# Third of four graph layers: a filled buffer, four predicated choices and a leaky step on ScalarE

**Profiler page.** The page is one execution under the profiler, slowest core; times in us unless marked ns, Lnnn a source line. Parts: engine busy times, 40 slices in busy tenths (PEclk is TensorE's granted clock), DMA queues, the critical chain, the costliest instruction groups (busy, mean ns, idle before and its releaser), DMA issues.

```text
span 984.9 us, 20770 instructions
## 1 busy us (share of the span) xinstructions
PE 859.3 (87%) x6148; PEld 671.8 (68%) x6148; DVE 805.4 (82%) x2348; ACT 753.0 (76%) x1685; POOL 652.9 (66%) x1012
## 2 busy tenths in 40 slices
PE   3799999999898987499997988998999999868887
PEld 1566667677666665378786767776777776757786
DVE  2688888888888876599995589999999999868884
ACT  1788889999888985699998576566666666289995
POOL 2125556546455555999998776777687687359995
PEclk9999999999999999799999899999999999979999
DMA  9776667777666561343441211121131130001112
GB/s 162 100 109 98 98 101 122 117 129 114 97 97 98 87 86 23 49 71 54 66 65 24 43 22 22 23 44 23 22 44 22 23 44 0 2 0 34 33 44 65
DMA packets 56894, 61.00 MB, mean 62 GB/s; under 512 B 3024, under 2 KB 44112, under 8 KB 56784
## 3 DMA queue, kind: packets, MB, share of 16 engines
q1 hardware_dynamic: 31440, 34.52, 21.0%
q0 software_dynamic: 25344, 25.17, 18.3%
HBM read 55.48 MB, written 4.19 MB: 61 GB/s over the span
## 4 chain that ended last, share of the span: by engine, by line
PE 58%; DVE 15%; issue 12%; ACT 9%; POOL 4%; DMA 2%; DVEq 0%; SPq 0%; ACTq 0%; POOLq 0%
PE gat_psO L1027 9%; PE att_psT L526 8%; PE kinds_psO L1328 6%; PE kinds_psS L1295 5%; PE kinds_psS L1297 5%; PE kinds_psS L1296 4%; DVE att_score L318 4%; PE gat_psT L984 3%; PE att_psO L542 3%; PE att_psS L511 2%; DVE kinds_not_first L1179 2%; DVE kinds_chosen L1147 2%; PE gat_psR L1000 2%; ACT att_prob L437 2%; PE gat_psW L1005 2%
## 5 line engine op out<-in xcount | busy, mean ns | idle before, releaser
L437 ACT ACTIVATE att_prob<-att_score,att_low 128x512 f32<-128x512 f32 x256 | 182.5, 717 | 37.7 <-DVE att_low L318 37.7
L318 DVE CUSTOM_DVE_ANT_0 att_score<-att_psS,att_away 128x512 f32<-128x512 f32 x256 | 167.7, 679 | 28.0 <-PE att_psS L511 16.3
L526 PE MATMUL att_psT<-all_kept,att_prob 128*128 128x128 f32 x1024 | 147.2, 276 | 9.7 <-DVE att_probT L328 7.8
L526 PEld LDWEIGHTS att_psT<-all_kept,att_prob 128*128 128x128 f32 x1024 | 121.0, 142 | 49.6 <-ACT att_prob L437 23.0
L1147 DVE COPY_PREDICATED kinds_chosen<-kinds_is_kind,kinds_psS 128x256 f32<-128x256 uint16 x384 | 136.5, 440 | 17.0 <-PE kinds_psS L1297 15.7
L446 ACT ACTIVATE att_probT<-att_psT 128x512 f32<-128x512 f32 x192 | 109.0, 586 | 9.6 <-PE att_psT L526 9.3
L1295 PE MATMUL kinds_psS<-kinds_hhi,kinds_ahi 128*128 128x512 f32 x256 | 115.9, 453 | 0.0
L511 PE MATMUL att_psS<-att_ks,att_qs 96*128 96x512 f32 x256 | 97.5, 455 | 20.5 <-issue 12.5
L1195 ACT ACTIVATE kinds_chosen<-kinds_psS 128x512 f32<-128x512 f32 x64 | 38.3, 598 | 83.8 <-PE kinds_psS L1301 83.8
L1297 PE MATMUL kinds_psS<-kinds_hhi,kinds_alo 128*128 128x512 f32 x256 | 101.7, 397 | 0.0
L1296 PE MATMUL kinds_psS<-kinds_hlo,kinds_ahi 128*128 128x512 f32 x256 | 100.5, 393 | 0.0
(11 more groups left out here) (135 smaller groups left out, 2204.7 us busy)
## 6 DMA issues: line engine op xcount, KB each, us to landing
all_adj<-in_adj POOLq DMA_DIRECT2D x48, 512.0 KB, 5.7
att_qs<-att_qhi SPq DMA_DIRECT2D x32, 256.0 KB, 6.9
att_ks<-att_khi SPq DMA_DIRECT2D x32, 256.0 KB, 7.4
all_x<-in_x SPq DMA_DIRECT2D x16, 256.0 KB, 9.4
att_qs<-att_qlo SPq DMA_DIRECT2D x16, 256.0 KB, 8.7
att_ks<-att_klo SPq DMA_DIRECT2D x16, 256.0 KB, 9.5
out<-all_x SPq DMA_DIRECT2D x16, 256.0 KB, 2.3
all_first<-in_first SPq DMA_DIRECT2D x1, 322.5 KB, 3.2
```

What stands on the lines that cost most here:

```text
L318: nc.vector.tensor_tensor_reduce(score[:, hd, :], psS[:, hd, :], away[:, b.par, nt * NODES:(nt + 1) * NODES], 1.0, FAR, ALU.add, ALU.min, ...
L437: nc.scalar.activation(prob[:, g % 2, hd, :], score[:, hd, :], ACT.Exp, bias=low[:, g % 2, hd:hd + 1], scale=-1.0, accum_out=total[:, b.pa ...
L526: last = nc.tensor.transpose(psT[:, hd % 2, mt, :], prob[:, g % 2, hd, mt * P:(mt + 1) * P], c["ident"])
```

**Timings so far.**

- median of 3 runs: 986.36 us (985.34 to 987.87)
- the profiled execution: 986.73 us, span 984.9 us
- PE busy: 859.3 us, 87%
- DVE busy: 805.4 us, 82%
- ACT busy: 753.0 us, 76%
- POOL busy: 652.9 us, 66%
- chain that ended last: PE 58%, DVE 15%, issue 12%, ACT 9%, POOL 4%, DMA 2%
- mean granted TensorE clock: 0.974 of full speed
- 50 to 370 us (first layer, 320 us): PE 296.1, DVE 269.2, ACT 284.7, POOL 167.2 us busy
- 700 to 900 us (third layer, then the fourth): PE 177.2, DVE 178.0, ACT 129.1, POOL 138.2 us busy

**Task.**

```python
h = hidden
def e_of(a):
    return _leaky(jnp.einsum('bid,bjd->bij', h * a[:, 0], h))     # slope 0.2
e0, e1, e2, e3 = (e_of(a0), e_of(a1), e_of(a2), e_of(a3))
alpha = jnp.where(adj == 1, e0, neg_inf)
alpha = jnp.where(adj == 2, e1, alpha)
alpha = jnp.where(adj == 3, e2, alpha)
alpha = jnp.where(adj == 4, e3, alpha)
alpha = jax.nn.sigmoid(alpha)
return jnp.einsum('bij,bjd->bid', alpha, h) + bias
```

**Change tried.** In the third layer ScalarE fills `chosen` with -BIG from a constant tile instead of copying the first kind into it. VectorE makes a fourth mask, makes the masks in two halves (of two tiles each) after the choices of the step, and writes all four kinds under masks. `not_first` and its matmul go. The leaky step is a Prelu on ScalarE from `chosen` into `alpha`, and the sigmoid then works in place on `alpha`. The order of all engines in the layer is changed, as are some orders where layers meet. In the first layer the order of instructions on DVE, ACT, PE and POOL is changed, with the same instructions.

```diff
     def on_dve(dve):
+        def kinds_of(b, half):
+            if b.n == 0 and half == 0:
+                nc.vector.memset(minus_big[:], -BIG).then_inc(s["big_ready"], 1)
+            cols = slice(half * 2 * NODES, (half + 1) * 2 * NODES)
+            code = codes[:, bass.ds((b.n * TILES + 2 * half) * NODES, 2 * NODES)]
+            dve.wait_ge(s["adjT_ready"], 4 * b.n + 2 * half + 2)
+            if b.n >= 1:
+                dve.wait_ge(s["score_taken"], 8 * (4 * (b.n - 1) + 2 * half + 2))
+            for kind in range(1, KINDS + 1):
+                last = nc.vector.tensor_scalar(is_kind[:, kind - 1, cols], code, float(kind), None, ALU.is_equal)
+            last.then_inc(s["kinds_ready"], 1)
...
-            for kind in range(2, KINDS + 1):
+            for kind in range(1, KINDS + 1):
                 for i in range(2):
...
-                    nc.vector.copy_predicated(chosen[:, t % 2, halves[i]], is_kind[:, kind - 2, cols[i]],
+                    nc.vector.copy_predicated(chosen[:, t % 2, halves[i]], is_kind[:, kind - 1, cols[i]],
                                               psS[kind - 1][:, halves[i]]).then_inc(s["score_taken"], 1)
-            dve.wait_ge(s["score_taken"], 6 * u + 6)
-            if due(u - 1):
-                dve.wait_ge(s["alpha_ready"], u - 1)
-            nc.vector.scalar_tensor_tensor(out=leaky[:, t % 2, :], in0=chosen[:, t % 2, :], scalar=SLOPE,
-                                           in1=chosen[:, t % 2, :], op0=ALU.mult,
-                                           op1=ALU.max).then_inc(s["leaky_ready"], 1)
...
-                nc.vector.tensor_scalar(not_first[:, b1.par, :], code, 1.0, -BIG, ALU.not_equal,
-                                        ALU.mult).then_inc(s["not_first_ready"], 1)
-                for kind in range(2, KINDS + 1):
-                    last = nc.vector.tensor_scalar(is_kind[:, kind - 2, :], code, float(kind), None, ALU.is_equal)
-                last.then_inc(s["kinds_ready"], 1)
+            if b1:
+                kinds_of(b1, 0)
+            if b1:
+                kinds_of(b1, 1)
...
     def on_act(act):
-        def take_first(b, t):
+        def fill(b, t):
...
-            nc.scalar.activation(chosen[:, t % 2, :], psS[0][:], ACT.Copy).then_inc(s["first_taken"], 1)
+            nc.scalar.activation(chosen[:, t % 2, :], minus_big[:], ACT.Copy).then_inc(s["filled"], 1)
...
+        def rises(b, t):
...
+            act.wait_ge(s["score_taken"], 8 * (4 * b.n + t + 1))
             if due(b.n - 1):
                 act.wait_ge(s["pv_done"], b.n - 1)
-            nc.scalar.activation(alpha[:, b.par, t, :], leaky[:, t % 2, :], ACT.Sigmoid
+            nc.scalar.activation(alpha[:, b.par, t, :], chosen[:, t % 2, :], ACT.Prelu, alpha=SLOPE
+                                 ).then_inc(s["leaky_ready"], 1)
+
+        def gates(b, t):
+            act.wait_ge(s["leaky_ready"], 4 * b.n + t + 1)
+            nc.scalar.activation(alpha[:, b.par, t, :], alpha[:, b.par, t, :], ACT.Sigmoid
                                  ).then_inc(s["alpha_ready"], 1)
...
     def on_pe(pe):
...
-                last = nc.tensor.matmul(psS[kd][:], alo[:, b.par, kd, cols], hi, start=False, stop=kd > 0)
-                if kd == 0:
-
-                    pe.wait_ge(s["not_first_ready"], b.n + 1)
-                    last = nc.tensor.matmul(psS[kd][:], c["ident_bf"][:],
-                                            not_first[:, b.par, t * NODES:(t + 1) * NODES], start=False, stop=True)
+                last = nc.tensor.matmul(psS[kd][:], alo[:, b.par, kd, cols], hi, start=False, stop=True)
                 last.then_inc(s["score_psum"], 1)
```

More of the change, by code:

```diff
@@ L269, in step @@
             b0, _, _, b3, b4 = found
+            if b4:
+                if b4.n == 0:
+                    pool.wait_ge(rows_got, 16)
+                post.on_pool(nc, pool, b4, s["yn_ready"], b4.n)
+            if b0:
+                if b0.n == 0:
+                    load_adj(b0)
+            if b0 and b0.n >= 1:
+                load_adj(b0)
             if b3:
@@ L275, in step @@
                                         1.0, 1.0, ALU.mult, ALU.mult).then_inc(s["spread_ready"], 1)
[L276 to L281, removed]
             if b4:
@@ L374, in step @@
             masked_scores(b2, 0, 2)
+            masked_scores(b2, 0, 3)
+            masked_scores(b2, 1, 0)
             if b3 and b3.n < BATCH - 1:
                 reciprocals(b3)
-            masked_scores(b2, 0, 3)
+            masked_scores(b2, 1, 1)
+            masked_scores(b2, 1, 2)
+            evacuate(b2, 0, 1)
+            if b1:
+                low_half(b1, "q", qhi, qlo, w["bqs"][:, 0:1])
+            masked_scores(b2, 1, 3)
+            if b3:
+                divided(b3)
+            masked_scores(b2, 2, 0)
+            masked_scores(b2, 2, 1)
+            evacuate(b2, 1, 1)
+            if b1:
+                low_half(b1, "k", khi, klo, w["bk"][:, 0:1])
+            masked_scores(b2, 2, 2)
+            if b1:
+                mask(b1)
             if b0:
@@ L380, in step @@
                 norm.moments_of(nc, dve, x_tiles(X, b0), b0)
[L381 to L395, removed]
             masked_scores(b2, 2, 3)
+            evacuate(b2, 2, 1)
+            masked_scores(b2, 3, 0)
+            masked_scores(b2, 3, 1)
             if b1:
                 values(b1)
[L399 to L402, removed]
             if b0:
                 norm.aggregates(nc, dve, b0)
-            masked_scores(b2, 3, 1)
             masked_scores(b2, 3, 2)
+            masked_scores(b2, 3, 3)
             if b3:
                 outputs(b3)
+            evacuate(b2, 3, 1)
             if b3:
@@ L470, in step @@
             exponentials(b2, 0, 2)
+            evacuate(b2, 0, 0)
             exponentials(b2, 0, 3)
@@ L484, in step @@
             exponentials(b2, 1, 3)
+            exponentials(b2, 2, 0)
             evacuate(b2, 1, 2)
-            exponentials(b2, 2, 0)
             exponentials(b2, 2, 1)
             evacuate(b2, 1, 3)
+            exponentials(b2, 2, 2)
             evacuate(b2, 2, 0)
-            exponentials(b2, 2, 2)
             exponentials(b2, 2, 3)
+            evacuate(b2, 2, 2)
             exponentials(b2, 3, 0)
-            evacuate(b2, 2, 2)
+            exponentials(b2, 3, 1)
             evacuate(b2, 2, 3)
-            exponentials(b2, 3, 1)
+            evacuate(b2, 3, 0)
             exponentials(b2, 3, 2)
-            evacuate(b2, 3, 0)
             exponentials(b2, 3, 3)
@@ L579, in step @@
                 rows_to_columns(b1)
+            transpose_probs(b2, 0, 0)
             scores(b2, 1, 1)
-            transpose_probs(b2, 0, 0)
             weigh(b3, 1, (0, 1))
@@ L584, in step @@
             scores(b2, 1, 3)
-            transpose_probs(b2, 0, 1)
+            scores(b2, 2, 0)
             if b1:
@@ L588, in step @@
                 nc.tensor.matmul(psW[:], w["wqT"][:], hT[:], start=True, stop=True).then_inc(s["q_psum"], 1)
+            transpose_probs(b2, 0, 1)
             transpose_probs(b2, 0, 2)
-            scores(b2, 2, 0)
             weigh(b3, 1, (2, 3))
@@ L607, in step @@
             scores(b2, 3, 0)
+            transpose_probs(b2, 1, 3)
             scores(b2, 3, 1)
-            transpose_probs(b2, 1, 3)
             if b1:
@@ L617, in step @@
             transpose_probs(b2, 2, 1)
+            scores(b2, 3, 2)
+            scores(b2, 3, 3)
+            transpose_probs(b2, 2, 2)
             weigh(b2, 0, (0, 1))
-            scores(b2, 3, 2)
-            transpose_probs(b2, 2, 2)
-            scores(b2, 3, 3)
             transpose_probs(b2, 2, 3)
@@ L631, in step @@
             transpose_probs(b2, 3, 0)
+            transpose_probs(b2, 3, 1)
             weigh(b2, 0, (2, 3))
-            transpose_probs(b2, 3, 1)
             transpose_probs(b2, 3, 2)
@@ L1012, in weighed @@
             elif last_layer:
-                pe.wait_ge(ahead["score_taken"], 24 * BATCH)
+                pe.wait_ge(ahead["score_taken"], 32 * BATCH)
             else:
@@ L1056, in layer2 @@
     ahi, alo = k.sb("ahi", [P, 2, KINDS, NODES], F32R), k.sb("alo", [P, 2, KINDS, NODES], F32R)
-    is_kind = k.sb("is_kind", [P, KINDS - 1, TILES * NODES], U16)
-    not_first = k.sb("not_first", [P, 2, TILES * NODES], BF16)
+    is_kind = k.sb("is_kind", [P, KINDS, TILES * NODES], U16)
+    k.at(124)
     h_new = k.sb("h_new", [P, ROW])
@@ L1065, in layer2 @@
     chosen = k.sb("chosen", [P, 2, NODES])
-    leaky = k.sb("leaky", [P, 2, NODES])
+    minus_big = k.sb("minus_big", [P, NODES])
     k.at(151.5)
@@ L1105, in step @@
                                ).then_inc(adj_got[b0.par], 16)
[L1106 to L1111, removed]
+            if b0:
+                norm.on_pool(nc, pool, b0, s["h_new_ready"], b0.n - 1)
             if b1:
@@ L1117, in step @@
                         pool.wait_ge(s["alo_ready"], read)
+                    if kd == 0:
+                        pool.wait_ge(s["hT_ready"], b1.n + 1)
```

(97 more changed lines are left out.)

50 lines of the change are left out of this document (15 added, 35 removed).

**Outcome.** The kernel now needs 4.0% less time.

The changed kernel took 946.41 us (943.93 to 947.84, 4 runs) against 985.85 us before (984.81 to 987.87, 4 runs): ratio 0.9595, 95% interval 0.9569 to 0.9621, so 39 us less.

The account below looks back on a forecast made before the run. VectorE and TensorE were taken to share the third layer's bound, at 18.68 us a batch; TensorE would then pace it at 16.8 us. 26 us there plus 2 us in the first layer gave 958 us, range 944 to 975.

Parts of the forecast that it names:

- the first layer's term: First layer: only the order changes, with engines about 90% busy; gain put at 2 us.
- the third layer's: Third layer: 1.9 us won a batch for about 14 steady batches, 26 us.
- The rival: Third layer, leaky step put back: mask product's removal won, leaky step had been hidden; 946 to 963 us, no chance given.
- the four identity products: TensorE, third layer: four products go, started 0.23 us apart from their successors; 0.9 us a batch.
- VectorE and TensorE share the bound of the third layer: Third layer, 18.68 us a batch: VectorE idles only about half a microsecond at a time, TensorE waits 1.26 us a batch.
- TensorE would be relieved by about 2.1 us a batch: Third layer: TensorE loses the 1.26 us wait for `not_first` and 0.9 us of identity products.
- TensorE would set the new pace, at 16.8 us: Third layer: TensorE's new bound is 18.68 - 2.1 = 16.6 us a batch, taken as 16.8 with small new waits.
- VectorE would be relieved by 1.8 us: Third layer, a batch: VectorE loses 5.7 us, gains 2.9 us of copies, about 0.7 for a mask, 0.3 for halves.
- The masks were put at 1.88 + 0.7 + 0.3 = 2.9 us: VectorE, third layer: a fourth mask adds about 0.7 us a batch, cutting the masks in halves another 0.3 us.
- the gain would be 1.9 us for 14 batches, 26 us: Third layer: going from 18.68 to 16.8 us a batch wins 1.9 us for about 14 steady batches, 26 us.
- Prelu and Sigmoid can alternate without reloading tables: ScalarE, third layer: no table load was put down to the last layer's Prelu, so alternating should need no reload.
- ScalarE's order might hold the fills back: Third layer: fills held back 1 us per tile lose its gain and 10 us more, 998 us; slower overall: 0.07.

**Why the prediction was right, and where it was off.**

The prediction was 958 us, faster, with a range of 944 to 975; the kernel took 946.4 us. Of the 12 us between, 7 lie in the first layer's term, 2.3 in the third layer's and 1.6 behind it.

The main cause of the measured gain is that the leaky step left VectorE, which paced the third layer. Moved alone, it took the kernel from 985.9 to 969.6 us, and a batch of the third layer from 18.68 to 17.46 us. Put back alone into the changed kernel, it took it from 946.4 to 985.1 us, a batch to 19.31 us with VectorE never idle, and the third layer's products to 301.9 us against 294.3 before the change. The rival, that the mask product and the wait for it were the whole gain, is excluded by these two runs: without the moved leaky step the other changes of the layer cost time, because four kinds under masks give VectorE more copies. Once the leaky step is away, TensorE is the limit (busy for 119.15 of 120 us), and then dropping the four identity products counts: the products' span goes from 276.7 us with the leaky step alone moved to 266.0 us. This last step holds the new orders and the half masks too, and no run had any of these alone; a run with one matmul a tile added back, as many as the identity products, cost 7.4 us, since VectorE hid half of their time.

Taking the steps one by one:

- That VectorE and TensorE share the bound of the third layer, and that TensorE would be relieved by about 2.1 us a batch, was right. TensorE's batch after is 16.94 us less 0.48 us idle, 16.46 us, which is 2.2 us below 18.68. The identity products were priced rightly at 0.23 us each, but their row was misread: they start 0.24 us after the matmul ahead and only 0.04 us before their successor, which in turn starts 0.41 us before the next, and it is the three gaps together, 0.69 us, that make 0.23 us a matmul.
- That TensorE would set the new pace, at 16.8 us, named the wrong engine beside nearly the right number. VectorE sets the 16.94 us: it is busy for 118.30 of 120 us, while TensorE stands 0.48 us a batch, for the low half of h that GpSimd now makes later, a wait that was not foreseen at this size. With one matmul a tile more on TensorE, 0.93 us a batch, ten batches grew from 16.93 only to 17.18 us in the mean; with one mask fewer on VectorE they fell to 16.45 us. The chain that ended last runs through TensorE here (from 714 to 736 us it has no piece of VectorE), so the chain alone would have named TensorE; the two runs decide. The two engines stand within half a microsecond of each other.
- That VectorE would be relieved by 1.8 us was too much: its busy time a batch fell from 94.4% of 18.68 us to 98.6% of 16.94 us, from 17.6 to 16.7 us. The choices took 10.99 us, a little under the 4 x 2.17 + 2.9 = 11.6 us reckoned. The masks were put at 1.88 + 0.7 + 0.3 = 2.9 us, and took 4.35 us; with the leaky step on VectorE, where GpSimd's addition of the bias did not fall on them, the same eight half masks (each the mask of one kind for two tiles) took 2.76 us. So the price of the instructions was right, and what they lost beside GpSimd was missing. It had been counted only on the side that went: `not_first`, priced at 1.77 us, took 0.66 to 0.69 us in four of the 16 batches before, and 1.77 us in the twelve where a subtraction of GpSimd lay on it. The loss of 1.1 us left with `not_first` and came back at the masks. The Trainium skill, "GPSIMD Engine Reference", section "Key points", says that GpSimd shares its SBUF interfaces with VectorE and contends with VectorE instructions in a two-port mode or with two SBUF inputs. The traces agree: a half mask takes 0.41 us at the median and 1.53 us at the longest, and a leaky step before, with two SBUF inputs, 0.70 and 1.81 us; in which mode the masks run no row shows, and no run took GpSimd's addition away alone.
- That the gain would be 1.9 us for 14 batches, 26 us, came near the 28.3 us measured through two errors that offset each other: 1.74 us a batch, but 28.3 / 1.74 = 16 batches' worth, since the ones at the layer's start and end gained too.
- That the first layer's order would bring 2 us is the term that was mis-sized most. With this order alone the kernel took 977.4 instead of 985.9 us, 8.5 us less. "About 90% busy" was read as little room, but TensorE was idle there for 16.65 us in 240 us, and this order alone left 5.18. The largest part of it, the wait ahead of the scores, fell from 8.1 to 0.8 us. That wait is for a DMA copy, and no engine's busy time shows it: 12.6 us after a batch's first scores the copy of k's low half is issued, it lands 9.3 us later (median), and 0.06 us after that the next batch's first scores start. With the new order it lands 8.7 us after its issue, and the layer from its first scores to those of the last batch took 323.3 instead of 330.9 us. VectorE's wait for the high half of k, 19.4 us in the same stretch, was not the cause: with that one pair swapped the kernel took 986.5 us, and VectorE waited as long for the transposed tiles. Which of the moves shortens the copy stays open.
- That Prelu and Sigmoid can alternate without reloading tables was right: five loads of 1.28 us in the whole run, before and after. The Trainium skill, "ScalarE: Activation LUTs", section "Table sets: the hidden batching unit", says that cheap functions stand in every table set; it does not list Prelu among its examples, and this trace shows it works beside Sigmoid.
- That ScalarE's order might hold the fills back did not happen: VectorE waited for a fill three times in the run, 2.2 us in all, though ScalarE's busy share from 680 to 800 us rose from 65% to 82%.

**What to carry to other kernels.**

When two engines share a bound, moving work from one to a third engine pays only down to the other's pace, and relieving that one pays only once the first is out of the way: here moving the leaky step alone won 16 us, and the mask product's removal, with the fourth choice that it brings and the leaky step left on VectorE, lengthened its layer by 8 us. Price a VectorE instruction with what GpSimd does beside it, since a collision can triple it, and do so for the instructions that go as well as for those that come. And a stage whose engines are 90% busy is not at its bound: sum the idle time of its fullest engine before calling a change of order small, and where the profile names no engine for a wait, look for the DMA or the engine whose work ends just before it does.

**What the runs showed of the hardware.**

- A half mask (128 x 1024, 16 bit, in SBUF) took 0.41 us at the median and up to 1.53 us in batches where a GpSimd addition of 1.48 us lay on the masks; the choices, which read the scores from PSUM, stayed at 0.34 us apiece back to back (10.99 us for 32) in the kernel after, with GpSimd at work beside them.
- A mask product (128 x 2048, 16 bit, in SBUF) took 0.66 to 0.69 us where no GpSimd subtraction lay on it, and 1.77 us in the twelve batches where one did.
- A copy of 256 KB by DMA landed 9.3 us after its issue in the median of the first layer before, and 8.7 us with that layer's new order; the scores that needed it started 0.06 us after it had landed.
- Prelu needed no table load of its own between Sigmoids: two loads stand at the sigmoid before and after the change.
